# Channel-major att-V product, and half-tile gate sums as ten rows, in a fused depool and gated-linear-attention kernel

**Trace summary.** One profiled execution on the slowest core, in us unless ns is written; L12 is line 12 of the kernel. 1 busy time (PEld: TensorE's weight loads), 2 busy tenths in 40 slices (PEclk: granted clock), 3 DMA queues, 4 the chain that ended last, 5 costly groups with the idle time before them and its releaser, 6 DMA issues.

```text
span 2413.2 us, 49186 instructions
## 1 busy us (share of the span) xinstructions
PE 2309.7 (96%) x16303; PEld 1799.7 (75%) x16303; DVE 1994.5 (83%) x4397; ACT 1276.8 (53%) x2519; POOL 1215.8 (50%) x940
## 2 busy tenths in 40 slices
PE   3499999999999999999999999999999999999998
PEld 2377787777777777777777778777777777777776
DVE  6678888888888888888888888888888888888885
ACT  2255555555555555555555555555555555555553
POOL 3245545544555555545555554554455555555553
PEclk9799999999999999999999999999999999999998
DMA  4233233233233223223323323323323322322320
GB/s 128 31 40 28 40 43 31 35 43 43 24 42 43 24 41 43 25 40 43 26 39 43 26 39 43 30 35 43 42 24 42 43 24 41 43 25 40 43 13 14
DMA packets 45041, 91.10 MB, mean 38 GB/s; under 512 B 9108, under 2 KB 9204, under 8 KB 45016
## 3 DMA queue, kind: packets, MB, share of 16 engines
q1 hardware_dynamic: 39968, 89.20, 29.5%
q10 hardware_dynamic: 5048, 1.59, 0.3%
HBM read 57.22 MB, written 16.78 MB: 31 GB/s over the span
## 4 chain that ended last, share of the span: by engine, by line
PE 53%; DVE 25%; ACT 10%; issue 10%; DVEq 1%; POOL 0%; SPq 0%; DMA 0%; ACTq 0%; POOLq 0%
PE pair_r L725 6%; PE pair_r L727 5%; PE pair_r L726 5%; PE pair_a L881 5%; DVE o L1214 4%; DVE att L1132 3%; PE pair_o L937 3%; PE pair_a L740 3%; ACT gate_l L587 3%; PE pair_o L938 2%; ACT gate_l L585 2%; PE pair_o L941 2%; PE pair_o L895 2%; PE pair_o L874 2%; PE pair_r L719 2%
## 5 line engine op out<-in xcount | busy, mean ns | idle before, releaser
L458 POOL TENSOR_TENSOR gate_lo<-gate_l,gate_hi 128x512 fp32r<-128x512 f32 x128 | 163.9, 1302 | 261.3 <-ACT gate_hi L604 261.3
L431 POOL TENSOR_TENSOR rs_a<-var_a,minus_half 128x2 f32<-128x2 f32 x64 | 45.2, 706 | 407.1 <-DVE var_a L1113 407.1
L632 ACT ACTIVATE v_e<-pair_r,onehot_rs 128x512 f32<-128x512 f32 x256 | 155.2, 690 | 31.0 <-PE pair_a L881 31.0
L484 POOL TENSOR_TENSOR rs<-var,minus_half 128x1 f32<-128x1 f32 x64 | 37.3, 583 | 248.3 <-DVE var L1292 248.3
L555 ACT CAST xhat_hi<-pair_o 128x512 fp32r<-128x512 f32 x64 | 37.5, 586 | 232.8 <-PE pair_o L719 232.8
L488 POOL TENSOR_TENSOR state<-state,dec 128x1280 f32<-128x1280 f32 x64 | 149.4, 2334 | 2.8 <-DVE state L1274 2.8
L436 POOL TENSOR_TENSOR state<-state,dec_first 128x1280 f32<-128x1280 f32 x64 | 149.6, 2337 | 0.3
L474 POOL TENSOR_TENSOR o<-o,g_silu 128x512 f32<-128x512 f32 x64 | 81.5, 1273 | 125.4 <-ACT q L624 125.4
L746 PEld LDWEIGHTS pair_o<-v,att 128*128 128x128 f32 x1024 | 121.3, 191 | 25.4 <-issue 23.8
L624 ACT ACTIVATE q<-o 128x512 f32<-128x512 f32 x64 | 40.4, 631 | 184.8 <-DVE e1p L1230 169.4
L476 POOL TENSOR_TENSOR o_rs<-o_var,minus_half 128x8 f32<-128x8 f32 x64 | 128.8, 2012 | 6.8
(11 more groups left out here) (396 smaller groups left out, 8124.4 us busy)
## 6 DMA issues: line engine op xcount, KB each, us to landing
ctx<-in_ctx SPq DMA_DIRECT2D x64, 512.0 KB, 3.6
xs<-in_x SPq DMA_DIRECT2D x64, 256.0 KB, 3.7
depool_last<-depool SPq DMA_DIRECT2D x64, 256.0 KB, 11.1
out<-x_late SPq DMA_DIRECT2D x64, 256.0 KB, 2.0
ctx<-in_L_xattn_W_in SPq DMA_DIRECT2D x1, 1024.0 KB, 6.3
q<-in_L_ffn_Wq SPq DMA_DIRECT2D x2, 256.0 KB, 7.7
state<-in_L_ffn_Wo SPq DMA_DIRECT2D x4, 128.0 KB, 8.7
b_in_s<-in_L_xattn_b_in ACTq DMA_DIRECT2D x1, 256.0 KB
```

What stands on the lines that cost most here:

```text
L458: g.tensor_tensor(gate_lo[:, z, :], gate_l[:, z, :], gate_hi[:, z, :].bitcast(F32), ALU.subtract).then_inc(s[lo], 1)
L632: last = sc.mul(v_e[:, e, :], bank[3][:, :], onehot_rs[:, e:e + 1])
```

**Old kernel.**

| what | value |
| --- | --- |
| median time | 2415.89 us |
| the profiled execution: its own time, its span | 2414.96 us, 2413.2 us |
| granted TensorE clock, share of full | 0.989 |
| TensorE busy | 2309.7 us, 96%, 16303 instructions |
| VectorE busy | 1994.5 us, 83% |
| ScalarE busy | 1276.8 us, 53% |
| GpSimd busy | 1215.8 us, 50% |
| chain that ended last | TensorE 53%, VectorE 25%, ScalarE 10%, issue 10% |

**Task.**

```python
def chunk_gla(q, k, v, gk, C=64):          # q,k,gk,v: [L, 8 heads, 64]
    g = jnp.cumsum(gc, axis=1)             # log gates summed within a chunk
    g_last = g[:, -1]
    qg, kg = qc * jnp.exp(g), kc * jnp.exp(-g)
    A = jnp.einsum('cthd,cshd->chts', qg, kg) * tril
    o_intra = jnp.einsum('chts,cshe->cthe', A, vc)
    k_out = kc * jnp.exp(g_last[:, None] - g)
    chunk_kv = jnp.einsum('cthd,cthe->chde', k_out, vc)
    decay = jnp.exp(g_last)
    # step: o_inter = qg_c @ S ; S = S * decay + kv
...
o = o_dense + o_sparse                     # sparse: gates of the chosen expert only
o = o * rsqrt(mean(o*o) + eps) * norm_w * silu(g)
return o @ Wo
```

**Change tried.**

`own` swaps its operands: the values are the weights, the attention block moves, and the result has channels on the partitions, with the two heads of a pair in the two partition halves of one bank. `dense` does the same with the state. ScalarE copies the bank to `o_base_t`, TensorE turns it back, and VectorE adds it to `o`. The half-tile sums become a product with ten columns of weights (two halves by one dense and four routed gates) and 512 moving columns; ScalarE takes the exponent of ten rows into `dec_rows`, four small transposes turn it, and a copy puts it into `dec`. The sigmoid moves from the buffer of q2 to that of x1 and its place in the streams of ScalarE and VectorE becomes later; GpSimd copies x1 earlier; VectorE makes the depool weights after the sums and not before them.

```diff
@@ buffers
-        half_r = sb("half_r", [P, 2], F32R)
-        z2_half = sb("z2_half", [P, 2, NE], F32R)
+        half_r = sb("half_r", [P, 2, SLOTS], F32R)
+        z2_half = sb("z2_half", [P, 2, SLOTS], F32R)
-        sig = q2
+        sig = x1
+        o_base_t = e1p
+        dec_rows = k1[0:2 * SLOTS, :]
@@ GpSimd, step
                 if live(a):
...
                     g.tensor_tensor(rs_a[:, :], var_a[:, :], minus_half[:, 0:2], ALU.pow).then_inc(s["a_rs"], 1)
+                if live(b):
+                    g.tensor_copy(x1_late[:, pb, :], x1[:, :]).then_inc(s["x1_moved"], 1)
                 if live(c):
...
@@ ScalarE, step
-                    (the three activations of sig: Exp, Ln, Exp, between q1 and gate_l)
...
-                    at(act, s["silu_made"], b)
                     sc.mul(q2[:, :], bank[6][:, :], fac_q[:, 0:1]).then_inc(s["q2_copied"], 1)
...
                     sc.copy(gate_hi[:, 1, :], gate_l[:, 1, :]).then_inc(s["l_hi2_made"], 1)
+                if live(c):
+                    at(act, s["o_base_made"], c)
+                    at(act, s["q1_turned"], c)
+                    sc.copy(o_base_t[:, :], bank[4][:, :]).then_inc(s["o_base_t_made"], 1)
...
+                    (decay_w, then sig: Exp, Ln, behind k2_exp; sig's last Exp behind e2m)
...
                     at(act, s["gt1_made"], b)
                     at(act, s["q1_turned"], b - 1)
+                    at(act, s["o_base_turned"], b - 1)
...
                     at(act, s["dec_made"], b)
-                    (three Exp of 128x8, 128x16, 128x16 from bank 2 into dec)
+                    at(act, s["kt1_made"], b)
+                    sc.activation(dec_rows, bank[2][0:2 * SLOTS, :], ACT.Exp).then_inc(s["dec_rowed"], 1)
...
+                    at(act, s["dec_turned"], b)
+                    at(act, s["state_made"], b - 2)
+                    at(act, s["dec_kept"], b - 2)
+                    sc.copy(dec[:, pb, :, :, :], bank[2][:, 0:2 * PAIRS * SLOTS].rearrange("p (a j s) -> p j a s", a=PAIRS, j=2))\
+                        .then_inc(s["dec_exped"], 1)
@@ TensorE, step
-                def own(pr, j):
-
-                    mm(pair_o[:, j, pr * DK:(pr + 1) * DK], att1[:, j, pr, :], v[:, pc, head_cols(pr, j)],
-                       start=(pr == 0), stop=False, skip_group_check=True)
+                def own():
+
+                    for pr in range(PAIRS):
+                        for j in range(2):
+                            mm(bank[4][rows(j), pr * P:(pr + 1) * P], v[:, pc, head_cols(pr, j)], att1[:, j, pr, :],
+                               start=(pr == 0), stop=False, skip_group_check=True)
...
-                            last = mm(pair_o[:, j, pr * DK:(pr + 1) * DK], q1_t[rows(j), pr, :], state[rows(j), pr, 0, :],
+                            last = mm(bank[4][rows(j), pr * P:(pr + 1) * P], state[rows(j), pr, 0, :], q1_t[rows(j), pr, :],
                                       start=False, stop=True, skip_group_check=True)
...
-                    for pr in range(PAIRS):
-                        own(pr, 0)
-                    at(pe, s["res_made"], c - 1)
-                    at(pe, s["silu_made"], c + 1)
-                    for pr in range(PAIRS):
-                        own(pr, 1)
                     at(pe, s["state_first"], c)
+                    own()
                     dense().then_inc(s["o_base_made"], 1)
...
                     routed(1, pair_a).then_inc(s["o_made"], 1)
+                    at(pe, s["o_base_t_made"], c)
+                    turn(4, o_base_t).then_inc(s["o_base_turned"], 1)
...
-                    for k in range(KC):
-                        for gate, first in ((gate_hi, True), (gate_lo, False)):
-                            mm(bank[2][:, 2 * k:2 * k + 2], gate[:, 0, k * P:(k + 1) * P], half_r[:, :],
-                               start=first, stop=not first)
-                        for gate, first in ((gate_hi, True), (gate_lo, False)):
-                            last = mm(bank[2][:, 8 + 8 * k:16 + 8 * k], gate[:, 1, k * P:(k + 1) * P],
-                                      z2_half[:, :, :].rearrange("p j e -> p (j e)"), start=first, stop=not first)
+                    at(pe, s["silu_made"], b)
+                    for z, sums in ((0, half_r), (1, z2_half)):
+                        sums = sums[:, :, :].rearrange("p j s -> p (j s)")
+                        mm(bank[2][0:2 * SLOTS, :], sums, gate_hi[:, z, :], start=(z == 0), stop=False)
+                        last = mm(bank[2][0:2 * SLOTS, :], sums, gate_lo[:, z, :], start=False, stop=(z == 1))
                     last.then_inc(s["dec_made"], 1)
...
+                    at(pe, s["dec_rowed"], b)
                     turn(4, kt1[:, pb]).then_inc(s["k1_turned"], 1)
+                    for k in range(KC):
+                        last = te.transpose(bank[2][:, 2 * SLOTS * k:2 * SLOTS * (k + 1)], dec_rows[:, k * P:(k + 1) * P],
+                                            ident[0:2 * SLOTS, 0:2 * SLOTS])
+                    last.then_inc(s["dec_turned"], 1)
@@ VectorE, step
-                    ve.tensor_scalar(sig[:, :], bank[2][:, :], -1.0, 87.0, ALU.mult, ALU.min).then_inc(s["g_neg"], 1)
                     at(dve, s["dec_made"], b - 1)
                     ve.tensor_scalar(gate_l[:, :, :], pair_z[:, :, :], -1.0, 87.0, ALU.mult, ALU.min).then_inc(s["z_neg"], 1)
+                    at(dve, s["x1_moved"], b)
+                    ve.tensor_scalar(sig[:, :], bank[2][:, :], -1.0, 87.0, ALU.mult, ALU.min).then_inc(s["g_neg"], 1)
...
-                    ve.tensor_tensor(g_silu[:, pb, :], bank[2][:, :], sig[:, :], ALU.mult).then_inc(s["silu_made"], 1)
...
-                    ve.tensor_tensor(w_depool[:, :], decay_w[:, :], in_past[:, :], ALU.mult).then_inc(s["dep_w_made"], 1)
-
                 for half, pair, made in ((0, pair_r, s["o_half_made"]), (1, pair_a, s["o_made"])):
...
+                    ve.tensor_tensor(w_depool[:, :], decay_w[:, :], in_past[:, :], ALU.mult).then_inc(s["dep_w_made"], 1)
+                if live(c):
+                    at(dve, s["o_base_turned"], c)
                     summed(dve, c, 2 * NE)
-                    halves = o[:, :].rearrange("p (j x) -> p j x", j=2)
-                    ve.tensor_tensor(halves, halves, pair_o[:, :, 0:PAIRS * DK], ALU.add).then_inc(s["o_sum"], 1)
+                    by_half = o[:, :].rearrange("p (j a d) -> p j a d", j=2, a=PAIRS)
+                    ve.tensor_tensor(by_half, by_half, bank[4][:, :].rearrange("p (a j d) -> p j a d", a=PAIRS, j=2),
+                                     ALU.add).then_inc(s["o_sum"], 1)
...
                     ve.tensor_tensor(e1p[:, :], q1[:, :], e1p[:, :], ALU.mult).then_inc(s["qt1_made"], 1)
+                    at(dve, s["sig_made"], b)
+                    at(dve, s["o_gated_made"], b - 2)
+                    ve.tensor_tensor(g_silu[:, pb, :], bank[2][:, :], sig[:, :], ALU.mult).then_inc(s["silu_made"], 1)
```

More of the change, by code:

```diff
@@ L227, in xattn_ffn @@
         s = {n: sem(n) for n in """
-            consts_made consts_selected weights_in weights_rounded lens_in small_in lens_float lens_turned lens_summed
-            prologue_step means_made centred g_scaled counts_ready w_in_turned hot_ready hot_used totals_ready tables_ready
+            consts_made consts_selected weights_in weights_rounded lens_in small_in lens_float lens_turned sums_made
+            prologue_step means_made centred g_scaled w_in_turned count_input_made hot_used tables_ready
             x_stats x_mean x_var a_rs xhat_turned xhat_t_made xhat_lo_made
@@ L238, in xattn_ffn @@
             hot_turned hot_t_made same_made same_used
-            gt1_made gt2_made dec_made gt1_exped gt2_exped dec_exped dec_kept
+            gt1_made gt2_made dec_made dec_rowed dec_turned gt1_exped gt2_exped dec_exped dec_kept
             qt1_made qt2_made k2d_made kt1_made kt2_made
             q1_turned k1_turned q2_turned k2_turned up_hi_made q1_t_made k1_t_made q2_t_made k2_t_made
-            a1_made a2_made a1_masked a2_masked state_first o_base_made o_half_made o_made o_sum o_sq_made kv0_made kv1_made kvd_made kv0_added kv1_added
+            a1_made a2_made a1_masked a2_masked state_first o_base_made o_base_t_made o_base_turned o_half_made o_made o_sum o_sq_made kv0_made kv1_made kvd_made kv0_added kv1_added
             state_added state_made o_summed o_var_made o_rs_made o_gated_made o_n_made
@@ L424, in step @@
                 pa, pb, pc = u, 1 - u, u
+                if live(b):
+                    at(pool, s["x1_made"], b)
+                    moved(pool, res_out, b - 2, pb)
                 if live(a):
@@ L441, in step @@
                     at(pool, s["x_stats"], a)
-                    at(pool, s["x1_made"], b)
-                    moved(pool, res_out, b - 2, pb)
                     g.tensor_tensor(xs[:, pa, :], xs[:, pa, :], b_in_s[:, :], ALU.add).then_inc(s["xb_made"], 1)
[L445 to L450, removed]
                 if live(a):
@@ L576, in step @@
```

(68 more changed lines are left out.)

**Effect.** New time over old: 0.9727, so faster.

The changed kernel took 2350.99 us (median of 4, 2346.19 to 2351.3) beside 2415.64 us of the kernel before: a ratio of 0.9727, 95% interval 0.971 to 0.9744. That is 64.65 us less, or 1.01 us for each of 64 tiles. The profiled execution took 2351.21 us, its span is 2349.5 us.

What follows compares the result with a forecast made beforehand. TensorE, busy 96% of the span, was taken to bound the steady part; -0.75 us on its queue and the vanished 0.32 us wait were put at -1.05 us a tile, -67 us, giving 2349 us, range 2327 to 2382.

Steps and rivals of the forecast that it cites:

- the terms for the products: TensorE's queue per tile: -0.9 att-V, +0.05 dense product, +0.44 turning back, -0.8 half-tile sums, +0.44 small transposes, put at -0.75 us.
- TensorE bounds the steady part: TensorE, busy 96% of the span: time taken from its queue comes off each of 64 tiles if no new wait replaces it.
- Att-V falls from 1.93 to about 1.05 us: Sixteen att-V passes on TensorE, 121 ns each, paced by wide weight loads; narrower weights and separate partition halves save 0.9 us.
- the dense product stays near 1.0: Dense state product on TensorE: 0.94 us before, about 1.0 us after, counted as +0.05 us.
- Turning the result back costs 0.44 us: Four added transposes on TensorE turn the channel-major result back, 0.44 us a tile.
- the sums shrink from 1.8 to 1.0: Sixteen half-tile sums become four 512-column products of about 0.24 us each, 1.0 us with a start penalty.
- the small transposes add at most 0.44: Four small transposes on TensorE for the half-tile sums, at most 0.44 us; with the shorter sums, 0.35 us saved.
- The 0.32 us wait before the V projection vanishes: TensorE's idle wait for VectorE's sum before the V projection, 0.32 us a tile, should go.
- the sigmoid moves behind the log gates: First reason for the wait to go: the sigmoid chain moves later; VectorE's dropped work was put at over 1 us in all.
- Moving the depool weights behind the sums helps: VectorE drops the depool weights, with the gate product, from in front of the sums: over 1 us in all.
- ScalarE's two new operations hide: ScalarE's copy of the channel-major output hides under the routed products, the ten rows' exponent under three blocks of transposes.
- The slower case: Half-wide products don't overlap: att-V stays near 1.9 us, dense doubles, about +1.0 us a tile, 2480 us; chance of slower 0.06.

**Why the prediction was right.**

The forecast was 2349 us with a range of 2327 to 2382; the time was 2351 us. The direction and the terms for the products were right, but that it came within 2 us is in part luck: two errors on the waits largely cancel, and a slip in adding up leans the right way (the terms given sum to -0.77 us on TensorE's queue and -1.09 us in all, which makes 2346 us; the forecast put -0.75 and -1.05).

The main cause is that the stretch of a tile from the start of the att-V product to the start of the V projection became 1.20 us shorter, 5.40 us in place of 6.60. The shorter products alone didn't do it; it took the later sigmoid with them. With both products changed but the sigmoid and the depool weights back in their old places, the stretch took 6.62 us and the kernel 2401.9 us, against 2401.1 us with the ten rows alone: the channel-major product brought nothing there, since TensorE only reached its second routed product 0.8 us earlier and waited 0.77 us for VectorE's `k_exp`, which stands behind the log gates. With the sigmoid alone put back the kernel took 2414.9 us, and the whole gain was gone. With the old half-tile sums in the changed kernel it took 2364.6 us: the channel-major product and the new order bring 51.2 us, the ten rows 13.6 us more. Per tile the parts are -1.20 us in that stretch, +0.43 us at a new wait behind it, and -0.26 us for the ten rows. Point by point:

- *TensorE bounds the steady part, so what is taken from its queue comes off each tile.* Half right. Behind the V projection it held: the ten rows gave 14.65 us alone and 13.6 us in the new order. Between att-V and the V projection it didn't: there the chain over ScalarE and VectorE set the pace in the old order, though TensorE was busy 96% of the span, and a saving of 0.8 us up to the second routed product came back as a wait.
- *Att-V falls from 1.93 to about 1.05 us, the dense product stays near 1.0.* Right: 1.03 and 1.02 us. The Trainium skill, "TensorEngine Tiling (Array Packing)", section "When to Use Tiling", gives this recipe for a moving side of 64: swap the operands and tile the columns. The trace agrees, 1.93 to 1.03 us. The reason given, wide weights that set the pace before, and overlap of two partition halves after, is half shown. With the halves no longer alternated the block took 1.51 us, so the alternation is worth 0.48 of the 0.90 us. The other 0.42 came without it, and that it is the narrower weight load is argued from the weight-load rows (191 ns for 128 columns, 136 ns for 64) and wasn't isolated.
- *Turning the result back costs 0.44 us, the sums shrink from 1.8 to 1.0, the small transposes add at most 0.44.* Right: 0.41 us, 1.77 to 1.02, and 0.34 us. Two blocks of transposes beside the small ones start 0.15 us later in sum, and the routed products take 0.17 us less; neither was in the forecast, and they cancel. The ten rows alone gave 14.65 us, 0.23 us a tile; by the rows it is 0.75 - 0.34 - 0.15 = 0.26.
- *The 0.32 us wait before the V projection vanishes, and no new one replaces it.* The old wait went, but it had held the queue for more than it shows: from the first cumulative product to the V projection it was 1.63 us before and 1.01 us after, 0.62 us. And a new wait of 0.19 us before the depool product holds it for 0.44 us. Net 0.18 us a tile where 0.32 was put.
- *The wait goes because the sigmoid moves behind the log gates, and because VectorE drops the gate product and the depool weights from in front of the sums, over 1 us.* The first reason holds, the second doesn't. The later sigmoid, with the depool weights early in both, took the time from 2401.9 to 2327.1 us. The chain of waits runs through the sigmoid's three activations on ScalarE, 2.0 us. The gate product of VectorE moves with them and wasn't tried alone, but behind it VectorE still stood idle for 0.45 us until ScalarE had the log gates, in the kernel before:

```profile
1218.11 0.69 DVE L1182 TENSOR_TENSOR g_silu<-pair_o,q 128x512 f32<-128x512 f32 x1
1219.25 1.22 DVE L1185 SCALAR_TENSOR_TENSOR gate_l<-gate_l,pair_z 128x1024 f32<-128x1024 f32 x1 [0.45 <-ACT gate_l L587]
```

- *Moving the depool weights behind the sums helps, and costs nothing there.* This is the step that failed. The move costs 24 us: with them alone back in front the kernel took 2327.1 us against 2351.0 us, with no wait left on TensorE in the steady part. They are small (0.77 us in that place), but stand between the last routed sum and the addition that frees the bank for the next product.
- *ScalarE's two new operations hide.* Right: TensorE shows no steady wait for either.
- *The slower case, in which half-wide products don't overlap (2480 us).* It didn't come. With the halves not alternated in att-V the kernel took 2379.4 us. The case was priced by 121 ns a pass; a pass to the same half takes 94 ns, and the dense product, whose two heads also differ in rows, wasn't tried so.

The terms add up: -0.90 + 0.08 + 0.41 - 0.75 + 0.34 for the products, -0.17 + 0.15 for neighbours, -0.62 + 0.44 for the waits, -1.02 us a tile by the traces, against 1.01 measured.

What stays open is how much the later sigmoid would bring with the token-major product; a kernel with both wasn't tried. The two are tied: the second bank of the token-major result is the one that holds the gate's input, so in the kernel before a semaphore holds the second half of att-V until VectorE has made the gate (`silu_made`). In the changed kernel VectorE starts the gate product only at 1232.31 us, 9.9 us after att-V of the same loop step has started at 1222.41 us. The product in one bank is what lets the sigmoid come so late without a wait there.

**What to carry to other kernels.**

A saving on the busiest engine counts only as far as the next engine's chain lets it: before counting it, follow the chain from the last common point to the next product, and look for work in the stream that the product doesn't need, as the sigmoid here. When such work is moved back, ask what it lands in front of: 0.7 us of depool weights between a sum and a freed bank took back 24 us. A product with 64 moving columns and 128 of weights can be worth turning round, with the two partition halves alternated, even if the result must be transposed back: on TensorE's queue it saved 0.90 us here and cost 0.49, and it came to nothing until the next engine's chain was shortened too. And look at which banks a result holds: here the freed bank is what let the sigmoid move.

**What the runs showed of the hardware.**

- A recorded wait of TensorE understates what it costs: 0.32 us recorded, 0.62 us lost before the V projection; 0.19 us recorded, 0.44 us lost before the depool product. The recorded wait is counted from the modelled end of the matmul before it, while in an undisturbed row of such matmuls (0.39 us each) the next starts 0.23 us after the last. Before the V projection the two starts lie 0.82 us apart, before the depool product 0.58 us; the depool product itself then holds the queue for 1.05 us, and for 0.95 us where it doesn't wait.
- A 128x128 multiply of VectorE with both operands in SBUF, the depool weights, takes a different time in each place, and in the two places read below it ends just after a GpSimd multiply. The lines of this multiply over the whole run (min/median/max ns), for the kernel before, the changed kernel, and the one with the sigmoid early and the depool weights late:

```profile
L1200 DVE TENSOR_TENSOR decay_w<-decay_w,in_past x64: 293/909/918, 91.1 to 2332.2; 128x128 f32<-128x128 f32 x64
```

```profile
L1217 DVE TENSOR_TENSOR decay_w<-decay_w,in_past x64: 293/766/1118, 93.1 to 2274.1; 128x128 f32<-128x128 f32 x64
```

```profile
L1221 DVE TENSOR_TENSOR decay_w<-decay_w,in_past x64: 293/1384/1392, 92.7 to 2336.3; 128x128 f32<-128x128 f32 x64
```

In the last of them it starts just after a GpSimd multiply and ends 0.15 us after it:

```profile
1226.64 1.38 DVE L1221 TENSOR_TENSOR decay_w<-decay_w,in_past 128x128 f32<-128x128 f32 x1
```

```profile
1226.58 1.29 POOL L465 TENSOR_TENSOR kt<-k,e1m 128x512 f32<-128x512 f32 x1 [1.84 <-ACT e1m L618]
```

In the changed kernel it is the same: GpSimd's multiply runs from 1228.94 to 1230.24 us, VectorE's from 1229.62 to 1230.39 us. The likely reading is that the two engines share a way to SBUF; no run isolated it. The Trainium skill, "GPSIMD Engine Reference", section "1. Specifications", lists the SBUF interfaces as shared with VectorE, with contention for instructions with two SBUF inputs; the trace agrees, 293 ns at best and 1384 ns in this place. Such a shared way would also explain why the kernel with the sigmoid early and the depool weights late is 13 us slower than the one with both parts of the order undone. By an estimate from these rows, a multiply of 0.77 us would have let the addition to `o` end 0.6 us earlier, at 1228.0 us, before the 1228.25 us at which the depool product could have started, and its wait would not be there.
